# A one-core vision block with routed experts: spare rows cleared at counted places, early tensor work taken off GpSimd, and a new order of the stages ahead of the experts

### What does this kernel compute?

```python
h = tok(x) + b + pos_emb                       # 1024 tokens x 192
h = h + attn(_layernorm(h), W_qkv, b_qkv) @ W_out + b_out      # 12 heads, sequences of 16
u = _layernorm(h)                              # then the ffn part:
xn = _layernorm(u) * norm1_w + norm1_b
u = u + (attention(xn @ qkv_w.T + qkv_b) @ proj_w.T + proj_b)
xn2 = _layernorm(u) * norm2_w + norm2_b
top_vals, top_idx = top_k(xn2 @ w_gate, 2)     # of 8 experts
gates = softmax(top_vals)
out = h + u + sum_e gates[:, e] * (gelu(xn2 @ W1[e] + b1[e]) @ W2[e] + b2[e])
```

### What does the change do?

- Room per expert in xs grows from 8 to 9 tiles. Ahead of the scatter only the one block behind all experts is written with blank. Once the last route stage has the counts, DVE copies them to `ends`; SyncE reads each count and writes one blank tile of 128 rows at the end of each expert's rows (8 small DMAs), and waits for them beside the scatters before the first slot tile is read.
- The remainders of the small weights (qkv 0, out, qkv 1) are made by DVE (low stages), not GpSimd.
- The biases of v and proj come from one more matmul per pair of tiles: ones times `rows_hilo`, a tile that holds the bias row in two parts. GpSimd's adds in post (j = 0 and 2) and DVE's adds of v go; ACT copies v out of PSUM. post.2 (the second norm into Y) is 4 ACT instructions per group.
- The patch sums (add) are stages of their own, so that DVE can stand elsewhere in the order than the tok products. FRONT is a new list.
- The load of expert 7 is issued by ACT, behind the lift of slot tile 0, not by SyncE ahead of the load of slot tile 2.

```diff
-ROOM = T // P
+ROOM = T // P + 1
 FRONT = """
-    tok.0.0 tok.0.1 ln.0.0 tok.1.0 turn.0.0 lift.0.0 tok.1.1 qk.0.0.0 qk.0.0.1 ln.0.1 qk.0.0.2 qk.0.0.3 qk.0.0.4
-    turn.0.1 lift.0.1 score.0.0 v.0.0.0 soft.0.0 qk.0.1.0 soft.0.1 v.0.0.1 score.0.1 flip.0.0 soft.0.2 mix.0.0
...
+    tok.0.0 add.0.0 tok.0.1 rows.0 tok.1.0 add.0.1 ln.0.0 turn.0.0 low.0 add.1.0 tok.1.1 lift.0.0 add.1.1
+    qk.0.0.0 v.0.0.0 qk.0.0.1 qk.0.0.2 ln.0.1 qk.0.0.3 turn.0.1 qk.0.0.4 v.0.0.1 low.2 score.0.0 lift.0.1
...
+    ln.4.1.1 gate.1 turn.4.1.1 lowd.6.0 lift.4.1.1 route.1 scat.2 lowd.6.1 scat.3 gate.2 high.7 lowd.6.2 route.2
+    lowd.7.0 keep.0 scat.4 lowd.7.1 scat.5 high.8 owner.0 lowd.7.2 scat.6 scat.7
 """
 # SyncE
-            sp.wait_ge(setup, 12)
-            sp.dma_start(xs.rearrange("(t p) c -> p t c", p=P),
-                         blank[:, :].unsqueeze(1).to_broadcast([P, EMPTY + 1, ROW])).then_inc(preset, 16)
+            sp.wait_ge(setup, 13)
+            sp.dma_start(xs[EMPTY * P:(EMPTY + 1) * P, :], blank[:, :]).then_inc(preset, 16)
...
+            sp.wait_ge(ends_ready, 1)
+            for e in range(EXPERTS):
+                end = sp.value_load(ends[0:1, e:e + 1], min_val=0, max_val=EMPTY * P)
+                sp.dma_start(xs[bass.ds(end, P), :], blank[:, :]).then_inc(preset, 16)
+            sp.wait_ge(preset, 16 * (EXPERTS + 1))
             sp.wait_ge(scattered, 16 * 2 * TILES)
             load_slots(0)
             load_slots(1)
-            sp.wait_ge(exp_lo, LOW_PARTS * 6)
-            load_expert(7)
 # GpSimd
-            split_small(0)
             for stage in ORDER:
...
-                elif stage[0] == "post":
...
-                        for i in range(GT):
-                            t = g * GT + i
-                            ins = nc.gpsimd.tensor_scalar(Y[:, t, :], H[:, t, :], mv[:, t, 0:1],
-                                                          rstd[:, g, 0, i:i + 1], ALU.subtract, ALU.mult)
...
-                    nc.gpsimd.tensor_tensor(res[:, s, :], res[:, s, :],
-                                            row.unsqueeze(1).to_broadcast([P, GT, D]), ALU.add).then_inc(post_done[g], 1)
-                elif stage == ("turn", 0, 0):
-                    pool.wait_ge(small_hi, 2)
-                    nc.gpsimd.tensor_tensor(out_lo[:, :, :, :], raw_out[:, :, :, :], out_hi[:, :, :, :].bitcast(F32),
-                                            ALU.subtract).then_inc(small_lo, 1)
-                elif stage == ("low", 1):
-                    split_small(1)
 # ScalarE
+                elif kind == "v":
...
+                    nc.scalar.activation(V[:, t:t + 2, :, 0:HD], src, ACT.Copy).then_inc(ring_free[RING[stage] % 2], 1)
+                elif kind == "post":
...
+                    for i in range(GT):
+                        t = g * GT + i
+                        ins = nc.scalar.activation(Y[:, t, :], H[:, t, :], ACT.Identity, scale=rstd[:, g, 0, i:i + 1],
+                                                   bias=shift[:, g, i:i + 1])
...
             lift_slots(0)
+            act.wait_ge(exp_lo, LOW_PARTS * (EXPERTS - 2))
+            act.dma_start(raw_e[:, (EXPERTS - 1) % 2, :], w_exp[EXPERTS - 1]).then_inc(ld_e[(EXPERTS - 1) % 2], 16)
             lift_slots(1)
 # VectorE
+                if twice:
+                    nc.vector.scalar_tensor_tensor(shift[:, g, here], mv[:, s, 0], -1.0, rstd[:, g, 0, here],
+                                                   ALU.mult, ALU.mult).then_inc(shift_ready, 1)
...
+            def split_small(stage):
+
+                n = stage[1]
+                dve.wait_ge(small_hi, (1, 3, 2)[n])
+                if n == 2:
+                    ins = nc.vector.tensor_tensor(out_lo[:, :, :, :], raw_out[:, :, :, :],
+                                                  out_hi[:, :, :, :].bitcast(F32), ALU.subtract)
+                else:
+                    ins = nc.vector.tensor_tensor(qkv_lo[n][:, :, :], raw_small[n][:, :, :],
+                                                  qkv_hi[n][:, :, :].bitcast(F32), ALU.subtract)
+                ins.then_inc(small_lo, 1)
+
+            def split_rows():
+
+                dve.wait_ge(ld_const, LD_CONST)
+                dve.wait_ge(setup, 13)
+                low = rows_hilo[TAIL:TAIL + 1, :, 0:D]
+                nc.vector.tensor_copy(rows_hilo[0:1, :, 0:D], rowsb[0:1, :, :])
+                link(nc.vector.tensor_copy(low, rowsb[TAIL:TAIL + 1, :, :]))
+                nc.vector.tensor_tensor(low, rowsb[TAIL:TAIL + 1, :, :], low.bitcast(F32), ALU.subtract) \
+                    .then_inc(rows_ready, 1)
...
-                    for i in range(2):
-                        t = g * GT + 2 * p + i
-                        src = pair_view(ring_bank(stage), D)[:, i, :].rearrange("p (h d) -> p h d", h=HEADS)
-                        bias = rowsb[:, 2 * n, :].rearrange("p (h d) -> p h d", h=HEADS)
-                        ins = nc.vector.tensor_tensor(V[:, t, :, 0:HD], src, bias, ALU.add)
-                    ins.then_inc(ring_free[RING[stage] % 2], 1)
...
+                    if w == LAST:
+                        nc.vector.tensor_copy(ends[:, :], count[:, n, :]).then_inc(ends_ready, 1)
 # TensorE
-            def project(key, g, p, w_hi, w_lo):
+            def project(key, g, p, w_hi, w_lo, bias=None):
                 bank = take_ring(key)
+                if bias is not None:
+                    nc.tensor.matmul(bank, ones[:, :], bias.unsqueeze(1).to_broadcast([P, 2, PADN]),
+                                     start=True, stop=False, skip_group_check=True)
```

More of the change, by code:

```diff
@@ new lines @@
+    qk.0.0.0 v.0.0.0 qk.0.0.1 qk.0.0.2 ln.0.1 qk.0.0.3 turn.0.1 qk.0.0.4 v.0.0.1 low.2 score.0.0 lift.0.1
+    soft.0.0 soft.0.1 flip.0.0 qk.0.1.0 high.1 score.0.1 soft.0.2 mix.0.0 soft.0.3 mix.0.1 flip.0.1 qk.0.1.1
+    qk.0.1.2 norm.0.0 mix.0.2 mix.0.3 qk.0.1.3 qk.0.1.4 norm.0.1 turn.1.0 low.1 lift.1.0 score.0.2 soft.0.4
+    soft.0.5 proj.0.0.0 flip.0.2 v.0.1.0 proj.0.0.1 v.0.1.1 mix.0.4 mix.0.5 high.2 ln.2.0 turn.2.0 score.0.3
+    lift.2.0 qk.1.0.0 soft.0.6 lowd.2.0 qk.1.0.1 norm.0.2 soft.0.7 flip.0.3 qk.1.0.2 qk.1.0.3 qk.1.0.4 mix.0.6
@@ new lines @@
+    mix.0.7 score.1.0 high.3 post.2.0 lowd.2.1 lowd.2.2 norm.0.3 soft.1.0 soft.1.1 turn.1.1 score.1.1 lift.1.1
+    soft.1.2 soft.1.3 proj.0.1.0 flip.1.0 proj.0.1.1 v.1.0.0 ln.2.1 v.1.0.1 flip.1.1 mix.1.0 mix.1.1 norm.1.0
+    turn.2.1 mix.1.2 lift.2.1 post.2.1 mix.1.3 lowd.3.0 qk.1.1.0 norm.1.1 lowd.3.1 turn.3.0 lift.3.0 qk.1.1.1
+    qk.1.1.2 lowd.3.2 proj.1.0.0 high.4 proj.1.0.1 qk.1.1.3 ln.4.0 qk.1.1.4 v.1.1.0 turn.4.0 lowd.4.0 score.1.2
+    lift.4.0 soft.1.4 v.1.1.1 score.1.3 soft.1.5 lowd.4.1 flip.1.2 high.5 mix.1.4 mix.1.5 lowd.4.2 lowd.5.0
@@ L74 @@
+    soft.1.6 lowd.5.1 soft.1.7 norm.1.2 flip.1.3 gate.0 mix.1.6 lowd.5.2 turn.3.1.0 lift.3.1.0 route.0 high.6
+    mix.1.7 scat.0 norm.1.3 proj.1.1.0 turn.3.1.1 lift.3.1.1 ln.4.1.0 proj.1.1.1 turn.4.1.0 scat.1 lift.4.1.0
+    ln.4.1.1 gate.1 turn.4.1.1 lowd.6.0 lift.4.1.1 route.1 scat.2 lowd.6.1 scat.3 gate.2 high.7 lowd.6.2 route.2
+    lowd.7.0 keep.0 scat.4 lowd.7.1 scat.5 high.8 owner.0 lowd.7.2 scat.6 scat.7
 """
@@ L225, in vit_moe_kernel @@
         raw_out = sb("raw_out", [P, 3, 2, PADN])
-        blank = sb("blank", [P, ROW])
         assert place[0] <= AT_W1
@@ L266, in vit_moe_kernel @@
         b1_all = sb("b1_all", [P, MORE, HC, EXPERTS])
+        rows_hilo = sb("rows_hilo", [P, 4, PADN], F32R)
+        shift = sb("shift", [P, GROUPS, GT])
+        blank = sb("blank", [P, ROW])
+        ends = sb("ends", [P, EXPERTS], I32)
         assert place[0] <= AT_EXP + EXPERTS * W_EXP
@@ L285, in vit_moe_kernel @@
         turn_full, turn_hi, main_out, xt_ready = (sem(n) for n in ("turn_full", "turn_hi", "main_out", "xt_ready"))
-        o_ready, mask_ready, pool_chain = (sem(n) for n in ("o_ready", "mask_ready", "pool_chain"))
+        o_ready, mask_ready, shift_ready, rows_ready = (sem(n) for n in (
+            "o_ready", "mask_ready", "shift_ready", "rows_ready"))
         post_done = [sem("post_done0"), sem("post_done1")]
@@ L298, in vit_moe_kernel @@
             "preset", "chosen_ready", "route_ready", "scattered"))
+        ends_ready = sem("ends_ready")
         owner_ready = sem("owner_ready")
@@ L400, in _ @@
             nc.gpsimd.memset(ones[:, :].bitcast(F32), 1.0).then_inc(setup, 1)
+            nc.gpsimd.memset(rows_hilo[:, :, :].bitcast(F32), 0.0).then_inc(setup, 1)
             nc.gpsimd.memset(blank[:, :], 0.0).then_inc(setup, 1)
@@ L404, in _ @@
                     (token[:, :], [[P, TILES]], 0, 1),
-                    (number[:, :], [[1, 2 * EXPERTS]], 0, 0), (steps[:, :, :], [[T, EXPERTS], [P, EXPERTS]], P, 0),
+                    (number[:, :], [[1, 2 * EXPERTS]], 0, 0), (steps[:, :, :], [[ROOM * P, EXPERTS], [P, EXPERTS]], P, 0),
                     (places[:, :, :], [[1, MORE], [ROOM, EXPERTS]], 1, 0)):
@@ L408, in _ @@
                                allow_small_or_imprecise_dtypes=True).then_inc(setup, 1)
```

(73 more changed lines are left out.)

16 lines of the change are left out of this document (removed).

### What did one profiled run look like?

One profiled execution on the slowest core, in us unless ns is written; L12 is line 12 of the kernel. 1 busy time (PEld: TensorE's weight loads), 2 busy tenths in 40 slices (PEclk: granted clock), 3 DMA queues, 4 the chain that ended last, 5 costly groups with the idle time before them and its releaser, 6 DMA issues.

```text
span 322.1 us, 9390 instructions
## 1 busy us (share of the span) xinstructions
PE 243.7 (76%) x3764; PEld 224.4 (70%) x3764; DVE 218.2 (68%) x493; ACT 127.6 (40%) x295; POOL 132.1 (41%) x214
## 2 busy tenths in 40 slices
PE   2959783794689948986866702799999999999640
PEld 2958573583667947865765701799999999999640
DVE  0175663177984878689687897389987666776445
ACT  1221511253262512346001406497566666665310
POOL 2090300008000090063075372066888788785510
PEclk9997995599585975999575555999999999999985
DMA  7999998000004400310044173512112111210037
GB/s 254 411 386 349 323 296 344 6 2 2 4 2 173 176 2 2 135 43 4 2 133 161 38 258 108 201 31 60 48 55 65 48 60 61 61 44 22 28 85 222
DMA packets 20154, 37.89 MB, mean 118 GB/s; under 512 B 1960, under 2 KB 16928, under 8 KB 19088
## 3 DMA queue, kind: packets, MB, share of 16 engines
q1 hardware_dynamic: 17808, 31.83, 29.7%
q0 software_dynamic: 1872, 4.49, 3.9%
q10 hardware_dynamic: 432, 0.97, 0.9%
HBM read 22.95 MB, written 14.33 MB: 116 GB/s over the span
## 4 chain that ended last, share of the span: by engine, by line
PE 33%; DVE 7%; DMA 6%; POOL 3%; issue 3%; SPq 1%; ACT 0%; POOLq 0%; DVEq 0%
PE psum L1160 12%; PE psum L1189 8%; PE psum L1173 4%; PE psum L1191 4%; POOL xs L509 3%; DMA xg<-xs 2%; PE psum L984 2%; DMA ys<-y_out,slot_row 2%; PE psum L1135 1%; DMA final<-ys 1%; SPq L386 1%; PE psum L1092 1%; DVE xt L740 1%; DMA xs<-X,slots 1%; DVE xt_lo L749 1%
## 5 line engine op out<-in xcount | busy, mean ns | idle before, releaser
L423 POOL TENSOR_TENSOR rstd<-var_eps,minus_half 128x4 f32<-128x4 f32 (+2 forms) x7 | 7.8, 1121 | 101.2 <-DVE var_eps L680 69.7
L1189 PE MATMUL psum<-wr,h_hi 128*128 (+1 forms) x138 | 42.7, 371 | 2.6 <-DVE h_lo L930 2.6
L1160 PE MATMUL psum<-wr,xg_hi 128*128 (+1 forms) x138 | 40.4, 347 | 0.0
L1191 PE MATMUL psum<-wr,h_lo 128*128 (+1 forms) x138 | 34.6, 251 | 0.0
L472 POOL DMA_INDIRECT ys<-y_out,slot_row x23 | 26.2, 1137 | 16.1 <-DVE y_out L920 14.2
L1160 PE MATMUL psum<-wr,xg_lo 128*128 (+1 forms) x92 | 31.4, 342 | 0.0
L1092 PE MATMUL psum<-V,St 32*32 32x17 f32 x1536 | 19.9, 197 | 13.2 <-issue 12.3
L1092 PEld LDWEIGHTS psum<-V,St 32*32 32x32 f32 x1536 | 18.6, 129 | 16.1 <-issue 13.9
L509 POOL DMA_INDIRECT xs<-X,slots x16 | 18.9, 1179 | 23.1 <-DVE X L856 19.0
L1189 PEld LDWEIGHTS psum<-wr,h_hi 128*128 128x128 f32 x138 | 26.0, 188 | 3.1 <-issue 3.0
L614 ACT ACTIVATE qkT<-psum,qkb 128x512 f32<-128x512 f32 x20 | 13.7, 687 | 35.2 <-PE psum L1029 35.1
(11 more groups left out here) (169 smaller groups left out, 644.2 us busy)
## 6 DMA issues: line engine op xcount, KB each, us to landing
raw_e<-in_w_exp SPq DMA_DIRECT2D x8, 1344.0 KB, 6.3
xs<-blank SPq DMA_DIRECT2D x1, 8840.0 KB, 35.5
xg<-xs SPq DMA_DIRECT2D x23, 136.0 KB, 2.1
patches<-in_xT SPq DMA_DIRECT2D x3, 768.0 KB, 10.8
raw_small<-in_wqkv SPq DMA_DIRECT2D x2, 896.0 KB, 8.7
final<-ys SPq DMA_DIRECT2D x8, 192.0 KB, 3.8
patches<-in_xT SPq DMA_DIRECT2D x2, 384.0 KB, 6.1
raw_out<-in_wout SPq DMA_DIRECT2D x1, 768.0 KB, 13.5
```

Source lines behind the costliest of these rows:

```text
L1160: ins = nc.tensor.matmul(o, x[:, b, s], w_cols(e, part * HID + half * HALFH, HALFH), start=(j == 0), stop=(j == 4))
L1189: nc.tensor.matmul(acc[:, 0:2 * D], h_hi[:, b, s], w_cols(e, at, 2 * D), start=(c == 0), stop=False, skip_group_check=True)
L1191: ins = nc.tensor.matmul(acc[:, 0:D], h_lo[:, b, s], w_cols(e, at, D), start=False, stop=(c == HC - 1), skip_group_check=True)
```

### What were the times without the change?

| what | before |
|---|---|
| time, median of 3 runs | 324.47 us (323.53 to 328.47) |
| profiled execution, its own time | 323.88 us |
| its span | 322.1 us |
| busy: PE, DVE, ACT, POOL | 243.7, 218.2, 127.6, 132.1 us |
| first matmul of slot tile 0 (up) to the last down | about 200.5 to 303 us of the span |
| PE and DVE busy in 0 to 200 us | 138.1 and 135.6 us |
| PE busy in 220 to 305 us | 82.4 of 85 us |
| writing xs with blank: size, to landing | 8840 KB, 35.5 us, issued at 14.03 |
| one 128x512 product (PE L1029, mean) | 0.45 to 0.54 us |
| one DVE subtraction of 128x1152 (L706, mean) | 1.35 us |
| the two adds of one v stage (DVE L761, mean of one) | 0.35 us |
| one rounding on ACT of 128x512 (L608) | 0.60 us |
| one scatter of a tile (POOL L509, mean) | 1.18 us |

### Did it help?

Run time went down by 3.5%.

The kernel after took 313.12 us (median of 4 runs, 312.17 to 314.92) beside 325.08 us of the kernel before (median of 4 runs, 323.53 to 328.47): a ratio of 0.9654, with a 95% interval of 0.9587 to 0.9721. The ratios compare fast runs alone and leave out any run over 1.5% above its kernel's fastest, here the one of 328.47 us. The profiled execution's span fell from 322.1 to 310.3 us.

What follows compares the result with a forecast made beforehand. Ahead of the experts, latencies between TensorE and VectorE bound the time. Savings 3.2 + 4 + 2.5 + 1.3 - 3 = 8 us, 9 with the order search, give 315.5 us, range 308.5 to 321.5.

Steps and rivals of the forecast that it cites:

- GpSimd's company, at the start: Ahead of the first transposes: a normalising pair takes 3.82 us beside GpSimd's remainder, 0.66 without; 3.2 us saved.
- GpSimd's company, elsewhere: The other normalising pairs ahead of the experts: 4 of 7.5 us saved, since part hides behind products.
- The early write of xs, 8.8 MB: Ahead of the experts: 8.8 MB of early HBM traffic goes; together with the freer order, 2.5 us saved.
- The new list: Stage order ahead of the experts: shares 2.5 us with the traffic; searching for fewer stalls lifts 8 us to 9.
- The sixteen bias products: On TensorE: about 0.45 us each, 7 us longer in all; a third shows, 2.5 us lost.
- The counted writes: Between counts (186.2) and scatters' end (195.9): eight blank writes, under 1 us each, fit in 9.7 us, cost nothing.
- The case that it gave for a slower kernel: Over 1.7 us per counted write, loads 6 us later; projections 7 us longer, unhidden: 329 us; chance of slower 0.03.
- Expert 7's load: At the end: slot tile 2's load no longer queues behind these weights; up to 1.65 us idle goes, 1.3 counted.
- ScalarE's copies: New copies on ScalarE, 0.5 us added.

### Why was the prediction right in its total, and wrong in most of its sizes?

The forecast was 315.5 us, between 308.5 and 321.5; measured were 313.1 us, 3.5% faster (2.8 to 4.1%). It came out so close by luck as much as by understanding, as the paragraph behind this list shows. The main cause of the gain is two of the parts: xs is no longer written whole ahead of time (8 small writes at counted places instead), and VectorE, not GpSimd, makes the three remainders of the small weights. With only these two put into the kernel before, it took 310.8 us (ratio 0.968, 0.954 to 0.981), as fast as the full change (0.965) within the noise. What each gives alone in the kernel before was not run. The two work in two ways: without the write TensorE's blocks of instructions come sooner, and without the remainders on GpSimd VectorE's normalising instructions are not held.

- **GpSimd's company, at the start: right in kind, sized too small.** The forecast counted 3.2 us, the difference of a normalising pair beside GpSimd's remainder (3.82 us) and alone (0.66). With the remainders put back on GpSimd in the kernel after, the first qk started 6.3 us later, and its two fastest runs took 318.4 and 318.8 us. Ahead of the pair another small VectorE instruction was held for 2.17 us (0.17 alone). Behind the pair TensorE, idle for 5.29 us, ran its next 24 patch products in 5.66 us for 4.07, with a granted clock of 0.83 over 20 to 40 us for 1.00. The step that was missed: the wait of an engine is paid again in its clock, and the pair was not the only instruction held. From the kernel before to the one after, the first qk product moved by 5.4 us (31.39 to 25.97).
- **GpSimd's company, elsewhere: about right in the old list.** The forecast took 4 of the other 7.5 us to be on the path. In the kernel before, one pair at 75 us took 5.80 us, with TensorE waiting for it; with the two parts it took 2.16, 3.6 us less. A pair at 29 us that was still stretched to 2.20 us by GpSimd's bias add made TensorE wait 0.95 us, and the counts came no later than without such adds (170.98 and 170.89 us). With the remainders back on GpSimd in the new list, all of the price fell at the start. It is not the sum over the group that counts, but which pair TensorE waits for.
- **The early write of xs, 8.8 MB: far too small.** The forecast gave 2.5 us to it together with the new order, and named no way in which it would cost. With the whole write put back into the kernel after, the time rose by 2.2%, some 7 us, though 3.3 us of counted writes went with it; so the write costs about 10 us there (worked out: 319.1 less 323.3 times 0.9654, that is 7.0, give or take 2.5, and 3.3). No engine waited for the data or for a load behind it. TensorE's stretches of idle "issue" time (no semaphore to wait for) at the first score and mix stages grew from 3.5 to 11.5 us. Each of them ended 1.2 to 1.6 us behind a 16 KB packet of the instruction queue, and beside the write these packets started later (6.2 us apart at the first two mix groups, 3.3 without it). With the write moved some 12 us later, behind the loads of the first two experts, the time was 321.9 us, and the gaps moved with the traffic: the third, closed by then for the early write (0.53 us), opened to 3.28 us.
- **The new list: it gave nothing that can be measured.** With the old list under the new code the kernel took 311.5 us (ratio 0.967, 0.961 to 0.973). The forecast had up to 1 us on it, and a share of the 2.5; the noise would hide that much.
- **The sixteen bias products: 2.5 us that do not show.** They are busy for 7.6 us; without them the ratio was 0.966 (0.961 to 0.971), the same. The intervals leave 2.7 us either way, and the profiled run without them read the counts 2.1 us earlier but ended only 0.5 us earlier, so that they mostly run where TensorE would stand idle is likely and not shown.
- **The counted writes: not free.** The forecast said under 1 us each, and 9.7 us of room. They took 1.18 us each; these 9.4 us alone would have fitted. What it left out is that the first goes out 1.3 us behind the counts and that the last lands 2.1 us after its issue, which the loads wait for. The first slot load came 5.72 us behind the last scatter for 2.44: 3.3 us. (The case that it gave for a slower kernel has the same hole: eight at 1.7 us are 13.6, which is 3.9 over the room, and the 6 us that it names need some 2 us of landing that it does not mention.)
- **Expert 7's load: the 1.3 us came, but not because another engine issues it.** In the kernel after TensorE no longer waits for slot tile 2 (1.65 us before). Its load went out at 188.88 us, 0.03 us ahead of expert 7's, and landed first. In the kernel with the whole write put back ScalarE issues expert 7's load too, but 0.24 us ahead of slot tile 2's, which then landed 0.2 us behind it, and TensorE waited 1.31 us. With the two parts alone SyncE still issues expert 7's load, 2.1 us ahead, and the wait is gone. So slot tile 2 does queue behind those weights, as the forecast had it; what decides is when they start.
- **ScalarE's copies (0.5 us)** were not tried alone. With the two parts, and VectorE's adds of v as before, the kernel was no slower and no faster than with the full change, so that nothing can be seen of their move.

So the total was right because errors cancel. By the traces of the kernel before, without and with the two parts, the start was sized too small by 2 us and the write by 2 to 4 (below), and 3 us of bias products and copies do not show; against that stand some 3 us for counted writes that were priced at nothing, and 1 us for the order that did not come. That turns the forecast's 9 us into 12 to 14 (an estimate), where 11.8 us of span were won. Prices measured by undoing one part in the kernel after do not add up to the microsecond: the write (10, with the 1.3 us of slot tile 2 in it) and the remainders on GpSimd (6), less the counted writes (3.3), make 13.

The kernel before set against the same kernel with the two parts shows where it was won. At the first qk product it is 5.3 us. TensorE's issue gaps of over a microsecond at the first mix and the qk behind it give 4.3 (5.42 and 1.77 us before, 1.56 and 1.34 with the two parts), the pair at 75 us gives 3.6. Up to the transposition of the third pair of softmax tiles (82.55 and 67.15 us) another 2.1 to 2.2 us go that I can't put down to one row. That makes 15.3 to 15.4, and the counts are read 15.3 us earlier (186.24 and 170.98). The counted writes take back 2.8 here, so the first slot load starts 12.5 us earlier (195.90 and 183.42).

The Trainium skill, in "SBUF — State Buffer" (section "Who interferes with whom"), says that a VectorE instruction in a mode with two ports and a GpSimd instruction exclude each other for the whole instruction, and that `tensor_scalar` is one that can do so. By that rule a normalising instruction waits for GpSimd's remainder to end, and the trace agrees: with the remainders back on GpSimd one of 3.42 us ran from 20.92 to 24.34 us, and the pair, recorded from 20.87 on, ended at 24.75, 0.41 us behind it, which is the time of its second instruction (0.37).

The same section of the Trainium skill says that DMA never contends with a compute engine. The trace agrees for the work itself, the 128 mix products taking 1.90 us with and without the write; but the time between such groups grew by 8 us, as TensorE's instructions come through the same DMA engines as the data.

### What carries over to other kernels?

A large transfer that no one waits for is not free: look at TensorE's idle "issue" time where its instructions are many and small, and at the packets of the instruction queue, with the traffic and without it, before calling the transfer hidden. When two engines stretch each other's instructions, count only the ones that a third engine waits for, and add what its clock loses behind the wait. Before believing in a new order of the stages, run the old order under the new code.

### What did the runs show of the hardware that was not expected?

- Where its instructions are many and small, TensorE runs out of them. In the kernel after it stands idle for 16.7 us in all at "issue" ahead of mix and score (13.0 and 3.7 us of the whole span) with no large write at all, and in 25 to 180 us each such gap of over a quarter of a microsecond ends 1.2 to 1.6 us behind a packet of 16 KB of the instruction queue.
- 8.8 MB of writes, at 348 GB/s in 40 to 60 us, raise that idle time by about 8 us, whether they run from 14 or from 26 us on. With the later write the granted clock in 40 to 60 us is 0.50, at the lower level of 1.2 GHz throughout, for 0.66 without.
- Reading a count and issuing its write on SyncE takes 1.18 us, where eight reads of the answers that it issues in a row with fixed addresses take 3.98 us, 0.50 each. The reading alone took from 0.27 to 0.98 us.
- While GpSimd subtracts two tiles in SBUF, a VectorE tensor_scalar instruction is held until that ends, however small: one on 128x4 elements took 2.17 us for 0.17 and ended 0.02 us behind GpSimd's. Other VectorE instructions beside the same subtraction are not held: the sum out of PSUM took 0.56 us and the statistics of a pair of tiles 0.62 us, as in the kernel after.
